# Computing each expert only for the tokens routed to it, in a conv/attention/mixture-of-experts kernel

## The chip, the cores and the metric

One core of one Trainium2 chip. The metric is the device time of one execution in microseconds (us), the median of the runs of a kernel.

## The reference

An input `x` of 2 x 32 x 32 positions with 128 channels passes through three stages, each added to what went in: a group norm and four Mamba scans (rows and columns, both directions), a layer norm and a small attention, and a layer norm and a mixture of experts. The change lies in the last one. `T` = 2048 tokens, `D` = 128, `E` = 8 experts, hidden width 512, the best two experts per token:

```python
logits = xt @ Wr + br                      # (2048, 8)
probs = jax.nn.softmax(logits, axis=-1)
top_p, top_idx = jax.lax.top_k(probs, 2)
weights = top_p / top_p.sum(axis=-1, keepdims=True)
xn = (xt - mu) * jax.lax.rsqrt(var + LN_EPS)
xe = xn[None] * ln_g[:, None, :] + ln_b[:, None, :]
h = gelu(jnp.einsum('end,edh->enh', xe, W1) + b1[:, None, :], approximate=False)
y = jnp.einsum('enh,ehd->end', h, W2) + b2[:, None, :]
sel = jnp.take_along_axis(jnp.transpose(y, (1, 0, 2)), top_idx[:, :, None], axis=1)
out = (weights[:, :, None] * sel).sum(axis=1)
```

All of it is float32.

## The kernel before

The kernel is written engine by engine, with semaphores by hand; each engine runs its own list in order. Tokens are 16 tiles of 128 (`NT`), or 4 chunks of 512 (`NQ`, `CH`).

**The scans** (up to about 880 us). 16 units of 8 steps. For unit `n`, SP writes the rows `xdbl` to DRAM (L267) and loads them back replicated over the partitions, four `b_rep` groups (L254) and four `c_rep` groups (L259), each behind a wait for the group's old reader; the first wait of a unit is for `xdbl` (L266). DVE scans (L651) and multiplies (L636), POOL multiplies (L354, L363), ACT makes exponentials (L483), PE sums states (L901).

**The tail** (from about 880 us). The tokens are assembled in `t_tok`, normalised (L696 on DVE, L539 on ACT), and pass through the attention, whose scores end at L970. Then 64 one-column products (L976) form the experts' biases `b1 + ln_b W1` in `b1_sb` (L748), and POOL scales W1 by `ln_g` (L377). The tokens are normalised again into `xn_tok`, transposed to `xnT` (L950 on PE, L528 on ACT), and 32 products give the router's logits (L983). DVE makes softmax, a rank by comparing every pair of the eight probabilities (L770 to L775; an expert whose rank is under 2 is chosen), and the weights `wsel` (L776 to L779), which are zero for the six experts not chosen.

**The expert loop** (L1004). For each chunk of 512 tokens and each expert, `expand` makes four 128x512 products with `w1_sb` (L992), ACT takes them out with Gelu (L561), `reduce` makes 16 products of 128x128 with `w2_sb` (L1000), and DVE adds `wsel` times the result, and `wsel` times `b2`, to `t_tok` (L793). PE runs `expand` of one expert ahead of `reduce` of the one before. SP writes each finished chunk out (L291). An fp32 product appears in the trace as two passes, so L1000 has 32 records for one expert and chunk.

Of the kernel before, what the change touches and what calls it, by code (L numbers as in the profile page):

```python
# [8 lines left out]
F32 = mybir.dt.float32  # L9

# [35 lines left out]
ADDS = 2 * CH // P  # L46
# [52 lines left out]
def build(nc, x, mh, mv, fc_w, fc_b, afc_w, afc_b, score_w, Wr, br, ln_g, ln_b, W1, b1, W2, b2, out):  # L99
    mam = (mv, mh)  # L100
    bc_dram = nc.dram_tensor("bc_rows", (2, 2 * S, CH), F32).ap()
    with ExitStack() as ctx:
# [28 lines left out]
        b1_sb = sb("b1_sb", [P, NE * HB])  # L131
# [3 lines left out]
        gn = sb("gn", [P, 96])  # L135

# [25 lines left out]
        s_w1, s_w2, b1_ready, s_alog = sem("s_w1"), sem("s_w2"), sem("b1_ready"), sem("s_alog")  # L162
        const_made, conv_scaled, skip_made = sem("const_made"), sem("conv_scaled"), sem("skip_made")
        w1_scaled = sem("w1_scaled")
# [19 lines left out]
        h_ps, h_act, o_ps, o_add, s_out = sem("h_ps"), sem("h_act"), sem("o_ps"), sem("o_add"), sem("s_out")  # L184
# [4 lines left out]
        xn_tok = b_rep[:, 2, :].rearrange("p (n c) -> p n c", c=C)  # L189
        xnT = b_rep[:, 3, :]  # L190
        hT, qT = c_rep[:, 0, :], c_rep[:, 1, :]
        w1_sb = xpad[:, :, :].rearrange("p m c -> p (m c)")[:, 0:NE * HID].rearrange("p (e h) -> p e h", e=NE)
        w2_sb = ring[:, 2:4, :].rearrange("p a c -> p (a c)").rearrange("p (n c) -> p n c", c=C)
        gel = ring[:, 4:6, :].rearrange("p r (h c) -> p r h c", c=CH)
# [14 lines left out]
        cmp_b = xi[:, 1, :, :].rearrange("p a c -> p (a c)").rearrange("p (n e f) -> p n e f", n=NT, e=NE)  # L209

# [19 lines left out]
        def _(sp):  # L230
# [30 lines left out]
            for n in range(UNITS):  # L261
# [25 lines left out]

            out_v = out.rearrange("b h w c -> (b h w) c").rearrange("(q n p) c -> q p n c", p=P, n=CH // P)
            for q in range(T // CH):
                sp.wait_ge(o_add, ADDS * (NE * (q + 1) + 2))  # L290
                sp.dma_start(out_v[q], t_tok[:, 4 * q:4 * q + 4, :]).then_inc(s_out, 16)  # L291
            sp.wait_ge(s_out, 16 * (T // CH))

        @block.gpsimd
        def _(pool):
            steps = [0]

            def link(ins):
# [20 lines left out]
                                    base=-1, pattern=[[1, NE], [-1, NE]], channel_multiplier=0))  # L319

# [53 lines left out]
            pool.wait_ge(s_w1, 16)  # L374
            pool.wait_ge(b1_ready, 1)
            for e in range(NE):
                pool.tensor_scalar(w1_sb[:, e, :], w1_sb[:, e, :], vec[:, ROW_LNG + e:ROW_LNG + e + 1], 1.0,  # L377
                                   ALU.mult, ALU.mult).then_inc(w1_scaled, 1)

        @block.scalar  # L380
        def _(act):
# [169 lines left out]
            empty(14, range(4), xnT)  # L551
# [3 lines left out]
            with act.Fori(0, T // CH) as q:  # L555
                for e in range(NE):
                    for hb in range(HB):
                        act.wait_ge(h_ps, NE * HB * q + HB * e + hb + 1)
                        if hb == 0 and e >= 2:
                            act.wait_ge(o_ps, NE * q + e - 1)  # L560
                        act.activation(gel[:, e % 2, hb, :], bank[hb][:, :], ACT.Gelu,  # L561
                                       bias=b1_sb[:, HB * e + hb:HB * e + hb + 1]).then_inc(h_act, 1)

        @block.vector
        def _(dve):
# [153 lines left out]
            dve.tensor_copy(e_sb[:, :], bank[5][:, 0:NT]).then_inc(o_add, 2 * ADDS)  # L719
            dve.wait_ge(o_add, 2 * ADDS)  # L720
# [7 lines left out]
            for image in range(2):  # L728
                for n in range(half):
# [17 lines left out]
            dve.wait_ge(tail_pe, 14)  # L747
            dve.tensor_tensor(b1_sb[:, :], bank[7][:, 0:NE * HB], vec[:, ROW_B1:ROW_B1 + NE * HB], ALU.add).then_inc(b1_ready, 1)  # L748

            lg = rt[:, 0, :].rearrange("p (n e) -> p n e", e=NE)  # L750
            dve.wait_ge(tail_pe, 19)
# [23 lines left out]
            link(dve.tensor_reduce(rt[:, 5, :], cmp_a.rearrange("p n e f -> p (n e) f"), AX.X, ALU.add))  # L775
            link(dve.scalar_tensor_tensor(rt[:, 6, :], rt[:, 5, :], 2.0, rt[:, 4, :], ALU.is_lt, ALU.mult))  # L776
# [6 lines left out]
            tiles = CH // P  # L783
            with dve.Fori(0, T // CH) as q:
                for e in range(NE):
                    for i in range(2 * tiles):
                        t_n = t_tok.rearrange("p (q n) c -> p q n c", n=tiles)[:, q, i % tiles, :]
                        w_n = wsel[:, :, :].rearrange("p (q n) e -> p q n e", n=tiles)[:, q, i % tiles, e:e + 1]
                        if i == tiles:
                            dve.wait_ge(o_ps, NE * q + e + 1)  # L790
                        dve.wait_ge(o_add, ADDS * (NE * q + e + 2) + i - tiles + 1)
                        src = b2_rep[:, e, :] if i < tiles else bank[4 + e % 2][:, C * (i - tiles):C * (i - tiles) + C]
                        dve.scalar_tensor_tensor(t_n, src, w_n, t_n, ALU.mult, ALU.add).then_inc(o_add, 1)  # L793

        @block.tensor
        def _(pe):
# [176 lines left out]
            pe.wait_ge(s_w1, 16)  # L973
            for e in range(NE):
                for hb in range(HB):
                    ins = pe.matmul(bank[7][:, HB * e + hb:HB * e + hb + 1], w1_sb[:, e, P * hb:P * hb + P],  # L976
                                    vec[:, ROW_LNB + e:ROW_LNB + e + 1], start=True, stop=True)
            ins.then_inc(tail_pe, 1)
# [6 lines left out]
            pe.wait_ge(w1_scaled, NE)  # L985
            pe.wait_ge(s_w2, 16)

            def expand(q, e):
                for hb in range(HB):
                    if e:  # L990
                        pe.wait_ge(h_act, NE * HB * q + HB * (e - 1) + hb + 1)
                    pe.matmul(bank[hb][:, :], w1_sb[:, e, P * hb:P * hb + P], xnT.rearrange("p (q c) -> p q c", c=CH)[:, q, :],  # L992
                              start=True, stop=True).then_inc(h_ps, 1)

            def reduce(q, e):
                pe.wait_ge(h_act, NE * HB * q + HB * (e + 1))
                pe.wait_ge(o_add, ADDS * (NE * q + e + 1))
                for i in range(CH // P):
                    for hb in range(HB):
                        ins = pe.matmul(bank[4 + e % 2][:, C * i:C * i + C], gel[:, e % 2, hb, P * i:P * i + P],  # L1000
                                        w2_sb[:, HB * e + hb, :], start=(hb == 0), stop=(hb == HB - 1))
                ins.then_inc(o_ps, 1)

            with pe.Fori(0, T // CH) as q:  # L1004
                for e in range(NE):
                    expand(q, e)
                    if e:
                        reduce(q, e - 1)
                reduce(q, NE - 1)
# [30 lines left out]
```

## Time and profile before

| | |
|---|---|
| runs of before, median (lowest to highest) | 1165.9 us (1163.51 to 1166.44) |
| the profiled execution, time | 1164.75 us |
| its span, first to last instruction | 1163.0 us |
| mean granted TensorE clock | 0.945 |
| busy: PE, DVE, ACT, POOL | 1017.7, 916.2, 642.5, 810.5 us |

A busy time is the sum over the span; the stages have different limits, so a share over all of it says little. The granted clock is in parts of full speed (2.4 GHz); 0.50 is the lower level, 1.2 GHz.

### The profile page before, as it was taken

The page shows a single profiled execution, that of the slowest core. Times are in us where ns is not written, and L with a number is a line of the kernel's source. Part 1 is how long each engine was busy: PE and PEld are TensorE (multiplying, and loading weights), DVE is VectorE, ACT ScalarE, POOL GpSimd, SP SyncE. Part 2 cuts the span into 40 slices and gives each one's busy share as a digit, 9 for nine tenths or more (in the row PEclk, how much of TensorE's full clock was granted, in tenths as well). Part 3 has the DMA queues.
Part 4 walks back from the last instruction along what each step waited for, and adds up shares of the span by engine and source line. Part 5 has one row for each costly group of instructions (what it writes and reads, how often), then busy time and mean ns, then how long its engine had stood idle before and what let it go on. Part 6 is the DMA issues. An engine that isn't in the chain of part 4 may idle for free.

```text
span 1163.0 us, 9858 instructions
## 1 busy us (share of the span) xinstructions
PE 1017.7 (88%) x3110; PEld 501.7 (43%) x3110; DVE 916.2 (79%) x812; ACT 642.5 (55%) x941; POOL 810.5 (70%) x247
## 2 busy tenths in 40 slices
PE   5758988988998898898888889898676999999998
PEld 4213333333433333343333334333233867676776
DVE  6199999999999999999999999999994453323323
ACT  1465757656675765667576566747442444434342
POOL 3259999999999999999999999999992100000000
PEclk9779999998999999999999989989888689999999
DMA  3434353444435345343534434355440000000000
GB/s 81 198 132 185 143 215 139 156 181 147 185 143 216 128 165 183 147 185 143 214 134 161 183 147 185 137 204 208 174 127 1 1 1 1 9 0 9 0 9 9
DMA packets 28394, 144.89 MB, mean 125 GB/s; under 512 B 4532, under 2 KB 8132, under 8 KB 11972
## 3 DMA queue, kind: packets, MB, share of 16 engines
q1 hardware_dynamic: 27700, 144.37, 33.1%
q8 instruction: 17, 0.28, 0.1%
q10 hardware_dynamic: 656, 0.07, 0.0%
q14 instruction: 21, 0.17, 0.0%
HBM read 142.33 MB, written 2.10 MB: 124 GB/s over the span
## 4 chain that ended last, share of the span: by engine, by line
PE 33%; DVE 27%; POOL 20%; issue 15%; ACT 4%; DMA 1%; DVEq 0%; POOLq 0%; ACTq 0%; SPq 0%
DVE ring L651 19%; POOL ring L363 12%; PE y_ps L1000 10%; PE da_ps L992 10%; DVE ring L636 6%; PE y_ps L901 4%; PE work L854 3%; POOL dt L340 3%; POOL u L343 3%; POOL ring L354 3%; PE work L976 1%; ACT da_ps L483 1%; ACT L430 1%; PE da_ps L802 1%; ACT L434 1%
## 5 line engine op out<-in xcount | busy, mean ns | idle before, releaser
L363 POOL TENSOR_TENSOR ring<-ring,c_rep 128x2048 f32<-128x2048 f32 x128 | 577.3, 4534 | 28.6 <-DVE ring L651 28.5
L651 DVE TENSOR_TENSOR_SCAN ring<-da_ps,ring 128x1024 f32<-128x1024 f32 x256 | 570.7, 2270 | 5.3 <-ACT da_ps L483 5.3
L901 PE MATMUL y_ps<-ring,ident 128*128 128x512 f32 x1024 | 485.4, 620 | 76.2 <-POOL ring L363 76.0
L483 ACT ACTIVATE da_ps<-dt,decay 128x512 f32<-128x512 f32 x512 | 329.9, 681 | 167.2 <-DVE ring L651 166.6
L901 PEld LDWEIGHTS y_ps<-ring,ident 128*128 128x128 f32 x1024 | 196.1, 197 | 355.9 <-issue 228.4
L636 DVE TENSOR_TENSOR ring<-u_ps,b_rep 128x2048 f32<-128x2048 f32 x96 | 217.7, 2268 | 29.2 <-ACT u_ps L460 14.7
L561 ACT ACTIVATE ring<-da_ps,b_sb 128x512 f32<-128x512 f32 x128 | 88.0, 687 | 125.6 <-PE da_ps L992 123.4
L793 DVE SCALAR_TENSOR_TENSOR b_rep<-y_ps,zs,b_rep 128x128 f32 x128 | 36.0, 344 | 147.3 <-PE y_ps L1000 147.3
L354 POOL TENSOR_TENSOR ring<-u,b_rep 128x2048 f32<-128x2048 f32 x32 | 145.4, 4543 | 0.0
L854 PE MATMUL work<-xpad,w_conv 128*128 128x512 f32 x256 | 126.7, 640 | 21.0 <-ACT xi L420 19.5
L1000 PEld LDWEIGHTS y_ps<-ring 128*128 128x128 f32 x1024 | 118.7, 192 | 13.4 <-issue 13.4
L1000 PE MATMUL y_ps<-ring 128*128 128x128 f32 x1024 | 118.8, 275 | 0.0
L992 PE MATMUL da_ps<-b_rep,xpad 128*128 x256 | 117.1, 603 | 0.0
L854 PEld LDWEIGHTS work<-xpad,w_conv 128*128 128x128 f32 x256 | 50.8, 204 | 93.2 <-issue 62.8
L992 PEld LDWEIGHTS da_ps<-b_rep,xpad 128*128 128x128 f32 x256 | 47.5, 194 | 49.4 <-issue 49.4
L340 POOL TENSOR_TENSOR dt<-dt,u 128x1024 f32<-128x1024 f32 x16 | 37.7, 2358 | 30.1 <-ACT u L454 30.1
L460 ACT ACTIVATE u_ps<-u 128x512 f32<-128x512 f32 x32 | 18.9, 590 | 59.5 <-POOL u L343 59.5
L867 PE MATMUL work<-xi,w_x 128*40 128x512 f32 x64 | 33.6, 651 | 18.7 <-ACT xi L430 18.6
L420 ACT ACTIVATE xi<-work,vec 128x512 f32<-128x512 f32 x32 | 21.8, 681 | 48.8 <-PE work L854 48.8
L343 POOL TENSOR_TENSOR u<-dt,xi 128x1024 f32<-128x1024 f32 x16 | 37.6, 2347 | 1.3
L873 PE MATMUL work<-xdbl,dtwT 8*128 8x512 f32 x64 | 36.8, 655 | 1.4 <-ACT u L446 1.4
L377 POOL TENSOR_SCALAR xpad<-xpad,vec 128x512 f32<-128x512 f32 x8 | 5.4, 696 | 45.4 <-DVE b_sb L748 45.4
(147 smaller groups left out, 548.8 us busy)
## 6 DMA issues: line engine op xcount, KB each, us to landing
b_rep<-bc_rows SPq DMA_DIRECT2D x64, 1024.0 KB, 4.6
c_rep<-bc_rows SPq DMA_DIRECT2D x64, 1024.0 KB, 4.6
xpad<-in_L_ffn_W_dram SPq DMA_DIRECT2D x1, 2048.0 KB, 11.0
bc_rows<-xdbl SPq DMA_DIRECT2D x16, 64.0 KB, 1.6
out_dram<-b_rep SPq DMA_DIRECT2D x4, 256.0 KB, 2.3
dt<-in_L_ffn_b_dram SPq DMA_DIRECT2D x1, 512.0 KB, 6.7
ring<-L_conv_mv_in_proj_w_dram SPq DMA_DIRECT2D x1, 256.0 KB, 6.5
ring<-L_conv_mh_in_proj_w_dram SPq DMA_DIRECT2D x1, 256.0 KB, 5.0
```

The lines of the kernel that those rows point to most:

```text
L340: pool.tensor_tensor(dt[:, h, :, :], dt[:, h, :, :], u[:, h, :, :], ALU.add).then_inc(dt_sum, 1)
L343: pool.tensor_tensor(u[:, h, :, :], dt[:, h, :, :], xi[:, h, :, :], ALU.mult).then_inc(u_done, 1)
L354: pool.tensor_tensor(ring[:, step % RING, :].rearrange("p (s t) -> p s t", t=CH), u[:, n % 2, d, :].unsqueeze(1).to_broadcast([P, SG, CH]) ...
L363: pool.tensor_tensor(ring[:, step % RING, :], ring[:, step % RING, :], c_rep[:, g, :], ALU.mult).then_inc(cmul_done, 1)
L483: act.activation(da_ps[:, CH * (2 * p + i):CH * (2 * p + i) + CH], dt[:, n % 2, d, :], ACT.Exp, scale=decay[:, place(n)[0], d, s:s + 1]).t ...
L561: act.activation(gel[:, e % 2, hb, :], bank[hb][:, :], ACT.Gelu, bias=b1_sb[:, HB * e + hb:HB * e + hb + 1]).then_inc(h_act, 1)
L636: dve.tensor_tensor(ring[:, step % RING, :].rearrange("p (s t) -> p s t", t=CH), u_ps[:, :].unsqueeze(1).to_broadcast([P, SG, CH]), b_rep[ ...
L651: dve.tensor_tensor_scan(h, a, h, 0.0, ALU.mult, ALU.add).then_inc(scan_done, 1)
L854: ins = pe.matmul(work[:, :], w_conv[:, m, d, tap, :], tokens(m, back, q, tap), start=(tap == 0), stop=(tap == TAPS - 1))
L901: ins = pe.matmul(y_ps[d][:, :], ident[:, :], ring[:, step % RING, CH * i:CH * i + CH], start=False, stop=(SG * g + i == S - 1))
L992: pe.matmul(bank[hb][:, :], w1_sb[:, e, P * hb:P * hb + P], xnT.rearrange("p (q c) -> p q c", c=CH)[:, q, :], start=True, stop=True).then_ ...
L1000: ins = pe.matmul(bank[4 + e % 2][:, C * i:C * i + C], gel[:, e % 2, hb, P * i:P * i + P], w2_sb[:, HB * e + hb, :], start=(hb == 0), stop ...
```

## The change

Each (token, expert) pair that is chosen gets a *slot*. DRAM holds `slot_rows`, with a region of 2048 + 128 rows for each expert; a row is 128 values and, in a 129th column, the row of `y_rows` to which its result belongs.

- In units 2 to 9, SP fills each region with a pad row, whose destination is past the real ones.
- After the rank, DVE runs a masked scan over the tokens of a partition, PE adds the counts of the partitions below (with a triangle `before` and `ones`), and DVE turns that into `slot_i`, each token's two slots, and into a table of 39 tiles: expert and first row of each. 39 is the most that any routing can need.
- POOL scatters the 16 tiles of normalised tokens twice (first and second choice; ACT makes the second copy), 32 indirect DMAs.
- For each of the 39 tiles, SP gathers 128 consecutive rows at an address read from the table; PE transposes them; DVE copies the tile's expert's weights to a fixed place, scales the rows by `ln_g` and `ln_b` on the way out of PSUM, and later adds `b2`; PE makes 4 products in `expand` and 4 in `reduce`, ACT four Gelus of 128x128; POOL scatters the result to `y_rows`.
- When every result has landed, SP loads both choices of all tokens back (8 DMAs), DVE adds them to `t_tok` with their weights, and SP writes the chunks out.

L976, L748, L377 and the loop at L1004 go. The diff, cut to its core (declarations, views and POOL's index tables are left out):

```diff
+TILES = (2 * T + NE * (P - 1)) // P
 @block.sync
+                if 2 <= n < 2 + NE:
+                    wait(sp, pad_made, 2)
+                    first = (n - 2) * (SPAN + P)
+                    sp.dma_start(slots[first:first + SPAN + P, :].rearrange("(k p) c -> p k c", p=P),
+                                 pad_row[:, :].unsqueeze(1).to_broadcast([P, (SPAN + P) // P, WROW])).then_inc(s_pads, 16)
...
+            sp.wait_ge(tiles_known, 2)
+            sp.wait_ge(s_scatter, 16 * 2 * NT)
+            for k in range(TILES):
+                at = sp.value_load(tab_i[0:1, 1, k:k + 1], min_val=0, max_val=SLOT_ROWS - P)
+                wait(sp, x_turned, k - 3)
+                wait(sp, dest_read, k - 3)
+                sp.dma_start(xs[:, k % 4, :], slots[bass.ds(at, P), :]).then_inc(s_xs[k % 4], 16)
+
+            for i in range(4):
+                sp.wait_ge(s_y[i], 16 * len(range(i, TILES, 4)))
+            for q in range(NQ):
+                for c in range(2):
+                    first = T * c + CH * q
+                    sp.dma_start(y_back[:, q, c, :, :], y_rows[first:first + CH, :].rearrange("(n p) c -> p n c", p=P)
+                                 ).then_inc(s_back[q], 16)
...
 @block.gpsimd
+            for c in range(2):
+                for n in range(NT):
+                    if c and n % 4 == 0:
+                        pool.wait_ge(copied, n // 4 + 1)
+                    pool.indirect_dma_start(
+                        slots[:, :], bass.IndirectOffsetOnAxis(ap=slot_i[:, NT * c + n:NT * c + n + 1], axis=0),
+                        rows[c][:, n, :], None).then_inc(s_scatter, 16)
+            for k in range(TILES):
+                pool.wait_ge(dest_read, k + 1)
+                pool.wait_ge(y_ready, k + 1)
+                pool.indirect_dma_start(
+                    y_rows[:, :], bass.IndirectOffsetOnAxis(ap=idx_i[:, k % 8:k % 8 + 1], axis=0),
+                    y_at[:, k % 4, :], None).then_inc(s_y[k % 4], 16)
...
 @block.scalar
+            for k in range(TILES):
+                act.wait_ge(h_ps, k + 1)
+                act.wait_ge(w_ready, 3 * (k + 1))
+                wait(act, o_ps, k - 1)
+                for hb in range(HB):
+                    act.activation(gel[:, k % 2, hb, :], bank[k % 2][:, P * hb:P * hb + P], ACT.Gelu,
+                                   bias=b1_at[:, k % 3, hb:hb + 1]).then_inc(h_act, 1)
...
 @block.vector
+            link(dve.tensor_scalar(sel, better, 2.0, None, ALU.is_lt))
+            link(dve.tensor_tensor_scan(run, run_mask, chosen, 0.0, ALU.mult, ALU.add))
+            dve.tensor_tensor(earlier, run, chosen, ALU.subtract).then_inc(slots_known, 1)
...
+            def weights(k):
+                expert[k] = dve.value_load(tab_i[0:1, 0, k:k + 1], min_val=0, max_val=NE - 1)
+                wait(dve, o_ps, k - 2)
+                dve.tensor_copy(w1_at[:, k % 3, :], w1_sb[:, expert[k], :]).then_inc(w_ready, 1)
+                dve.tensor_copy(w2_at[:, k % 3, :], w2_sb[:, expert[k], :]).then_inc(w_ready, 1)
+                dve.tensor_copy(b1_at[:, k % 3, :], vec[:, ROW_B1:ROW_B1 + NE * HB].rearrange("p (e h) -> p e h", e=NE)
+                                [:, expert[k], :]).then_inc(w_ready, 1)
+            def slots_in(k):
+                dve.wait_ge(x_turned, k + 1)
+                dve.tensor_scalar(xt_at[:, k % 3, :], bank[2 + k % 2][:, 0:P], scale[:, bass.ds(expert[k], 1)],
+                                  shift[:, bass.ds(expert[k], 1)], ALU.mult, ALU.add).then_inc(x_ready, 1)
+                dve.tensor_tensor(idx_i[:, k % 8:k % 8 + 1], xs[:, k % 4, C:C + 1], spare_row[:, k % 4:k % 4 + 1],
+                                  ALU.min).then_inc(dest_read, 1)
+            def slots_out(k):
+                dve.wait_ge(o_ps, k + 1)
+                if k >= 4:
+                    dve.wait_ge(s_y[k % 4], 16 * (k // 4))
+                dve.tensor_tensor(y_at[:, k % 4, :], bank[4 + k % 2][:, 0:C], b2_rep[:, expert[k], :],
+                                  ALU.add).then_inc(y_ready, 1)
+            for k in range(TILES + 2):
+                if k < TILES:
+                    weights(k)
+                    slots_in(k)
+                if k >= 2:
+                    slots_out(k - 2)
...
 @block.tensor
+            for k in range(TILES):
+                if k + 2 < TILES:
+                    turn_slots(k + 2)
+                if k + 1 < TILES:
+                    expand(k + 1)
+                reduce(k)
```

## Rows read from the trace of the kernel before

**Rows 1.** Busy time by windows: us, then PE, PEld, DVE, ACT, POOL, clock, DMA.

```profile
876.00:932.00 56.00, 45.18 (x207) 35.48 (x206) 25.38 (x121) 20.15 (x37) 7.80 (x9) 0.74 0.00 1
932.00:1160.00 228.00, 227.01 (x1281) 164.05 (x1281) 78.91 (x272) 93.40 (x133) 0.00 (x0) 0.99 0.01 4
```

**Rows 2.** The chain that ended last, from 880 us: start, us, what.

```profile
909.83 13.57 PE work L976 x64
...
923.40 3.53 PE da_ps L950 x16
...
927.60 4.61 PE u_ps L983 x32
...
945.24 3.44 PE da_ps L992 x8
948.67 3.57 PE y_ps L1000 x32
...
1151.86 7.16 PE y_ps L1000 x64
```

**Rows 3.** Timeline of ACT and DVE around the routing: start, us, group.

```profile
920.80 3.19 ACT L539 ACTIVATE b_rep<-b_rep,zs 128x128 f32<-128x128 f32 x8 [0.74 <-DVE zs L691]
...
939.85 1.22 DVE L775 TENSOR_REDUCE u<-xi 128x128 f32<-128x1024 f32 x1
...
941.11 0.29 DVE L776 SCALAR_TENSOR_TENSOR u<-u 128x128 f32<-128x128 f32 x1
...
942.04 0.29 DVE L779 TENSOR_TENSOR zs<-u 128x128 f32<-128x128 f32 x1
...
952.37 1.13 DVE L793 SCALAR_TENSOR_TENSOR b_rep<-y_ps,zs,b_rep 128x128 f32 x4 [4.83 <-PE y_ps L1000]
```

**Rows 4.** DVE's groups by form: busy us, mean ns, idle before.

```profile
L651 DVE TENSOR_TENSOR_SCAN ring<-da_ps,ring 128x1024 f32<-128x1024 f32 x256 | 570.7, 2270 | 5.3 <-ACT da_ps L483 5.3
...
L608 DVE TENSOR_SCALAR xpad<-tT_sb,gn 128x1024 f32<-128x1024 f32 x4 | 3.8, 987 | 0.0
...
L617 DVE COPY w_conv<-da_ps 128x512 f32<-128x512 f32 x3 | 1.9, 682 | 0.0
...
L754 DVE TENSOR_TENSOR u<-u_ps,zs 128x128 f32<-128x128 f32 x1 | 0.3, 292 | 8.6 <-PE u_ps L983 8.6
...
L719 DVE COPY zs<-y_ps 128x16 f32<-128x16 f32 x1 | 0.2, 175 | 7.1 <-PE y_ps L970 7.1
```

**Rows 5.** DMA issues: size, and median us from issue to landing.

```profile
b_rep<-bc_rows SPq DMA_DIRECT2D x64, 1024.0 KB, 4.6
...
xpad<-in_L_ffn_W_dram SPq DMA_DIRECT2D x1, 2048.0 KB, 11.0
bc_rows<-xdbl SPq DMA_DIRECT2D x16, 64.0 KB, 1.6
out_dram<-b_rep SPq DMA_DIRECT2D x4, 256.0 KB, 2.3
```

**Rows 6.** SP's issue of an output DMA: ns min/median/max.

```profile
L291 SPq DMA_DIRECT2D out_dram<-b_rep x4: 372/380/395, 992.1 to 1160.3; - x4
```

**Rows 7.** SP's waits from 60 to 860 us: total us, times, longest.

```profile
SPq L266 <- ACT xdbl L439: 129.3, 14, 10.7
```

**Rows 8.** POOL's groups by form.

```profile
L326 POOL TENSOR_SCALAR ring<-ring,conv_w 128x128 f32<-128x128 f32 x16 | 5.6, 379 | 7.0 <-DMA conv_w<-in_L_conv_mh_conv_w_dram 7.0
```

**Rows 9.** Windows chosen for PE's clock (columns as in rows 1).

```profile
67.00:74.00 7.00, 0.38 (x1) 0.21 (x2) 7.00 (x4) 5.44 (x7) 4.08 (x1) 0.50 0.00 0
...
102.00:109.00 7.00, 4.72 (x11) 1.70 (x10) 5.97 (x4) 3.33 (x6) 6.86 (x4) 0.90 0.47 193
...
151.00:158.00 7.00, 3.70 (x8) 1.44 (x8) 5.94 (x5) 2.25 (x4) 6.86 (x5) 1.00 0.85 335
158.00:165.00 7.00, 6.68 (x12) 2.93 (x13) 7.00 (x4) 3.84 (x7) 7.00 (x2) 0.76 0.31 126
...
910.00:915.00 5.00, 5.00 (x25) 5.00 (x25) 4.48 (x20) 1.50 (x2) 0.00 (x0) 0.50 0.00 0
```

More of the change, by code:

```diff
@@ L372, in _, with counts @@
                     prep(step // 8 + 1)
[L374 to L378, printed above, removed]
+            def counts(to, pattern, base=0, channel=0):
+                return pool.iota(to, pattern=pattern, base=base, channel_multiplier=channel,
+                                 allow_small_or_imprecise_dtypes=True)
@@ new lines, in _ @@
+            pool.wait_ge(cmul_done, STEPS)
+            pool.wait_ge(bu_pool, STEPS // 4)
+            for c in range(2):
+                counts(rows[c][:, :, C], [[P, NT]], T * c, 1).then_inc(dest_made, 1)
+            pool.memset(before, 1.0).then_inc(sort_const, 1)
+            pool.wait_ge(sort_const, 1)
+            pool.affine_select(out=before, in_=before, compare_op=ALU.is_ge, fill=0.0, base=-1, pattern=[[1, P]],
+                               channel_multiplier=-1).then_inc(sort_const, 1)
@@ L550, in _ @@
             normalise(xn_tok, t_tok, 6)
-            empty(14, range(4), xnT)
+            empty(13, range(4), xnT)
             act.wait_ge(tail_dve, 8)
             act.activation(rt[:, 2, :], rt[:, 1, :], ACT.Exp).then_inc(tail_act, 1)
[L555 to L562, printed above, removed]
+            act.wait_ge(norm_dve, NT)
+            act.wait_ge(norm_act, NT)
+            for q in range(NQ):
+                act.activation(rows[1][:, 4 * q:4 * q + 4, 0:C], rows[0][:, 4 * q:4 * q + 4, 0:C],
+                               ACT.Copy).then_inc(copied, 1)
+            for k in range(TILES):
[5 more added lines that the diff above has]
+                                   bias=b1_at[:, k % 3, hb:hb + 1]).then_inc(h_act, 1)
         @block.vector
@@ L780, in _ @@
                                    rt[:, 3, NT:2 * NT].unsqueeze(2).to_broadcast([P, NT, NE]), ALU.mult))
-            dve.wait_ge(s_b2, 16)
[L783 to L793, printed above, removed]
+            dve.wait_ge(tail_pe, 19)
@@ new lines, in _, with small_of @@
+            dve.tensor_copy(slot_i[:, :], slot_f).then_inc(slots_known, 1)
+            def small_of(t):
+                return t[:, 0:NE]
+            link(dve.tensor_copy(small_of(total), bank[5][:, P:P + NE]))
+            link(dve.tensor_tensor(over, small_of(total).unsqueeze(2).to_broadcast([P, NE, 16]), thresh, ALU.is_gt))
+            link(dve.tensor_reduce(small_of(tiles_of), over, AX.X, ALU.add))
+            link(dve.tensor_tensor_scan(small_of(last_tile), ones[:, 0:NE], small_of(tiles_of), 0.0, ALU.mult, ALU.add))
@@ new lines, in _ @@
+            for q in range(NQ):
+                dve.wait_ge(s_back[q], 16 * 2)
+                for c in range(2):
+                    for i in range(4):
+                        n = 4 * q + i
+                        if c:
+                            dve.wait_ge(final, 8 * q + i + 1)
+                        dve.scalar_tensor_tensor(t_tok[:, n, :], y_back[:, q, c, i, :], weight[:, NT * c + n:NT * c + n + 1],
+                                                 t_tok[:, n, :], ALU.mult, ALU.add).then_inc(final, 1)
@@ L1004, in _ @@
[L1004 to L1009, printed above, removed]
+            pe.wait_ge(slots_known, 1)
+            pe.matmul(bank[5][:, 0:P], before, chosen, start=True, stop=False)
+            pe.matmul(bank[5][:, 0:P], ones, earlier, start=False, stop=True)
+            pe.matmul(bank[5][:, P:P + NE], ones, run.rearrange("p (e n) -> p e n", e=NE)[:, :, NT - 1], start=True,
+                      stop=True).then_inc(tail_pe, 1)
@@ new lines, in reduce @@
+            def reduce(k):
+                pe.wait_ge(h_act, HB * (k + 1))
+                wait(pe, y_ready, k - 1)
+                for hb in range(HB):
+                    ins = pe.matmul(bank[4 + k % 2][:, 0:C], gel[:, k % 2, hb, :], w2_at[:, k % 3, C * hb:C * hb + C],
+                                    start=(hb == 0), stop=(hb == HB - 1))
+                ins.then_inc(o_ps, 1)
+            turn_slots(0)
+            turn_slots(1)
+            expand(0)
+            for k in range(TILES):
[4 more added lines that the diff above has]
+                reduce(k)
```

155 lines of the change are left out of this document (117 added, 38 removed).

## The prediction

> **What bounds the kernel now.** I read the table by stages first, then the chain of waits, then the engines' groups by form, the DMA table, and the clock by windows. The stage table splits the tail at 932 us: of the 228 us behind it PE is busy 227, while DVE has 79, ACT 93 and POOL nothing [rows 1]. The reader should see that the expert loop is a pure TensorE stage at full clock (0.99 of 2.4 GHz); what other engines do there costs nothing. The chain shows its beat: one expert on 512 tokens is 3.44 us of expand and 3.57 us of reduce, 7.01 us, 32 times, from 932 to 1159.0 [rows 2]. Every expert is computed for every token and six of eight results get weight zero. Four token tiles share a beat, so a tile of 128 costs PE 1.75 us. The routing (rank ready at 941.07, weights at 942.33 [rows 3]) hides behind the first beats. What follows the loop is 4 us.
>
> Ahead of 932 the kernel is bound elsewhere (DVE, POOL), and the change touches that part only through eight DMAs. So the account is: what replaces 932 to 1163?
>
> **The change, part by part.** *Removed.* 64 expert-bias products, 13.57 us on the chain [rows 2]. Their going does not give that back: the transposes behind them need normalised rows, and ACT ends these only at 923.99 (920.80 + 3.19 [rows 3]), so the last four transposes (0.21 us each at the half clock) end at 924.8 instead of 926.9. Against it, PE idles before, and the 32 router products may run at half clock: 64 passes in 13.57 us are 0.212 us each at granted clock 0.50 [rows 2, 9], 6.8 us in place of 4.61. Minus 2.1 and up to plus 2.2: I take zero, ±2, and keep the rank at 941.07. POOL's eight scalings of W1 went on beside other work: zero.
>
> *Added, hidden.* Eight pad DMAs of 1,096 KB on SP's queue, one in each of units 2 to 9. Output rows of the same 512-byte kind took 2.3 us for 256 KB [rows 5], so about 9.8 us each. They sit ahead of the wait for the next unit's xdbl, where SP stands idle 9.2 us a time (129.3 over 14 [rows 7]); the unit's own b and c loads are issued before them, and DVE and POOL wait for no such load anywhere between 60 and 860 us. Zero; with that cover gone, 8 x 9.8 = 78 us. POOL's index tables and ACT's copies fall in idle time.
>
> *Added, bare: the sort.* Between rank and first scatter, DVE does a comparison (0.29), a scan of 128 elements (0.42, scaling the 1024-element scan of 2.27 above a 0.16 floor [rows 4]) and a subtraction (0.29): 942.2 with gaps of 0.04 [rows 3]. PE then makes six short passes at 0.21, 1.3 us, behind which four old DVE operations hide; then 1.6 us of DVE (three operations of 0.29, a reduction of 256 elements at 0.42, a copy at 0.18). Slots are known at about 945.2; the old loop had PE at its matmuls from 932 on.
>
> *Added, bare: the scatter.* 32 indirect DMAs, one behind another on POOL, all landed before SP may gather. The trace has no DMA on POOL. Bound below: 0.38, both the issue of a DMA on SP [rows 6] and POOL's own 128x128 operation [rows 8]. Above: 2.3, as if POOL were held until 512-byte rows land [rows 5]. Neither is near, so I take the middle, 1.34. 32 x 1.34 + 2.0 to land = 44.9: gathers start at 990.1.
>
> *The tiles.* 39 tiles are fixed, whatever the routing. PE needs 17 passes a tile, 16 x 0.1116 (3.57/32 [rows 2]) + 0.2 = 2.0 us, nearly the old 1.75 for a third of the tiles. DVE needs more: two copies of 128x512 between SBUF tiles. Their nearest row is the SBUF-to-SBUF scaling of 1024 columns at 0.99, or 0.57 for 512; with PSUM as source 0.68 was measured [rows 4]. With the bias copy 0.17, the scaled eviction 0.29, the index 0.17 and the output add 0.29 [rows 4] that is 2.06; gaps 0.18; two hand-overs from PE at 0.13 (952.24 to 952.37 [rows 2, 3]), 0.26. A register load per tile is in no row: nothing at least, 1.6 (the shortest DMA round trip [rows 5]) at most; I take the 0.38 of a queue's own instruction [rows 6]. Sum 2.88, so 2.9 us a tile, from 2.5 to 4.1. ACT's four Gelus at 0.40 (3.19/8 [rows 3]) are 1.6, POOL's scatter 1.34, SP 0.8: all under it. Buffers are three and four deep, so gather (1.6) and scatter land in time. Filling: register load, issue and landing 2.4, transpose, eviction and hops 0.6: 993.1. Then 38 x 2.9 = 110.2: 1103.3. The last tile drains through expand 0.9, Gelu 1.6, reduce 0.9, add and hops 0.8, scatter 1.34 + 2.0: 1110.8.
>
> By the Trainium skill ("DMA: Bandwidth & Descriptors", Latency and other measured facts) a tensor load has a floor of about 0.6 us; as an estimate 2.9 becomes 3.1 and the total 1141. The trace has no such load to agree or not.
>
> *The way back.* 2 MB return from DRAM in eight loads. A 2 MB weight load took 11.0; eight times the 2.3 of 256 KB is 18.4 [rows 5]. The last quarter's eight weighted adds take 2.3. 13.3 to 20.7, I take 17.0: 1127.8. Issue and landing of the last output, 2.7: span 1130.5.
>
> The profiled run of before had 1163.0 of span in 1164.75 of time, so 1132.3; its median, 1165.9, lies 1.15 above that run: **1133 us**, 33 faster, 2.8%. 231 us (932 to 1163) become 198.5: the tiles give back two thirds of the matmuls, and sort, scatter and return cost 58 + 20 us in which PE does nothing.
>
> **Rivals.** *POOL sets the pace (slower).* Price 2.3 an indirect DMA, and POOL's descriptor work cannot overlap DVE's two copies (1.14), so a tile takes 3.4: scatter +30.7, tiles +20, last scatter +1: 1185. For it: 71 such DMAs stand in one queue, and 32 of them have no cover at all. Against: no row of POOL and DVE here shows either waiting for the other's ports. It decides, i.e. ends the gain, from about 2.03 us each on (33 x 0.69 + 38 x 0.27 = 33). The Trainium skill ("SBUF — State Buffer", SBUF: two separate sides) says that fp32 SBUF copies on DVE lock GpSimd out of its port, so that it cannot write descriptors. By that rule alone, at 1.34, a tile would take POOL 2.5, still under 2.9, and the sum stays.
>
> *DVE's sequencer is slower than its arithmetic.* A register load of 1.6 in place of 0.38 makes a tile 4.1: 1179; the gain is gone at 1.25. For: five addresses a tile hang on that register. Against: the old loop's adds, addressed by register, ran at 0.28 apiece (four in 1.13 [rows 3]).
>
> *PE at half clock.* 17 x 0.212 + 0.2 = 3.8 a tile: 1167, no change. PE comes cold out of 50 idle us: with 0.38 busy us in 7 the clock was 0.50 [rows 9]. Against: in stretches with PE busy 4.72 and 3.70 of 7 us it was 0.90 and 1.00, though the one behind them had 0.76 [rows 9]; the tiles would have it busy 2.0 of 2.9.
>
> **How the numbers follow.** 0.3% is 3.5 us, about what this measurement tells from no change. Forecast, DVE sets a tile of 2.4 to 3.5 us and POOL's price is under 2.03: 0.60. POOL's price above: 0.20. Register load: 0.12, half of it still under 1.25. Half clock: 0.08, mostly inside 0.3%. So faster 0.65, same 0.08, slower 0.27. The range holds 8 in 10: below, 0.7 a scatter and 2.4 a tile take off 21 and 19: 1093; above, the POOL rival, 1185. All low bounds together (0.38, 2.3, 13.3) would give 1074. The forecast's own range is 1093 to 1162.
>
> **What the new profile would show.** Right: PE empty from about 942 to 990; POOL's 32 issues at 1.1 to 1.6 us; the first gather near 990; gaps of 2.6 to 3.2 between the tile evictions, with DVE over 70% busy and its waits on PE short; PE clock mostly 1.00; last scatter near 1110; 17 us to the last add. The part before 932 unchanged. Wrong: POOL issues at over 2 us or uneven; DVE idle with no releaser ahead of its copies (register load); DVE waiting on s_y (scatters late); units 2 to 9 longer than units 10 to 15 (pads); a first gather long after the last scatter.

## The result, and the profile after

The changed kernel takes 1098.13 us in the median (1094.59 to 1099.76), the kernel before 1165.81 in the same comparison: a ratio of 0.9419, 95% interval 0.9392 to 0.9446, or 67.7 us less. The forecast was 1133 us, 33 less: the sign is right and the time lies inside the range, but half of the gain was missed. The profiled execution of after is the lowest of its runs, 1094.59 us with a span of 1092.6; its mean granted clock is 0.905, against 0.945 before.

Busy time of after by windows, with the columns of [rows 1] and [rows 9]: us, then PE, PEld, DVE, ACT, POOL, clock, DMA share and GB/s. The first three rows are the sort, the scatter, and the tiles with the return; the fourth is the inside of the tile loop; the last three are the 24 us in which the loop starts.

```profile
932.00:945.00 13.00, 1.45 (x6) 1.36 (x6) 11.76 (x30) 0.00 (x0) 2.15 (x2) 0.50 0.02 6
945.00:990.00 45.00, 2.00 (x8) 1.71 (x9) 3.54 (x12) 1.28 (x1) 29.06 (x30) 0.50 0.16 51
990.00:1092.00 102.00, 81.17 (x657) 75.72 (x655) 64.38 (x258) 44.60 (x156) 37.94 (x39) 0.90 0.29 80
1000.00:1064.00 64.00, 62.77 (x521) 58.45 (x521) 45.19 (x184) 34.80 (x122) 29.70 (x31) 1.00 0.23 65
985.00:993.00 8.00, 5.00 (x22) 4.71 (x23) 3.01 (x12) 1.49 (x6) 0.00 (x0) 0.50 0.20 50
993.00:1001.00 8.00, 7.79 (x64) 7.31 (x63) 4.66 (x19) 4.23 (x16) 2.91 (x3) 0.95 0.16 41
1001.00:1009.00 8.00, 7.79 (x68) 7.31 (x67) 5.58 (x23) 4.38 (x16) 3.89 (x4) 1.00 0.25 70
```

The hole in PE is there as forecast: from 942 to 988 almost nothing but POOL runs. Then comes what was not forecast: inside the tile loop PE, which was put at 2.0 us of each 2.9, is busy 62.77 of 64 us; DVE, which was to be the bound, has 45.19.

The chain of after, from the rank on (start, us, what); it answers to [rows 2]:

```profile
935.46 1.23 DVE u L882
...
941.44 0.89 issue
942.33 1.19 POOL slot_rows L477
...
982.02 2.40 DMA slot_rows<-c_rep,slot_i
...
986.66 1.77 DMA ring<-slot_rows
...
1060.08 0.89 PE y_ps L1185 x8
...
1074.17 2.26 DMA y_rows<-ring,idx_i
...
1078.10 5.33 DMA c_rep<-y_rows
1083.46 5.60 DVE b_rep L973 x21
```

Read as an account against the forecast's span of 1130.5 us, with places from this chain, the timeline and the profile's own end:

| stretch | forecast | after | difference |
|---|---|---|---|
| start to rank (L882 ends) | 941.07 | 936.68 | -4.4 |
| rank to first scatter | 4.1 | 5.65 (942.33) | +1.5 |
| first scatter to first gather's issue | 44.9 | 43.2 (985.50) | -1.7 |
| to the first scaled eviction | 3.0 | 2.7 (988.16) | -0.3 |
| 38 tiles, first scaled eviction to last | 110.2 | 80.8 (1068.97) | -29.3 |
| drain, to the last result landed | 7.5 | 7.4 (1076.43) | -0.1 |
| return and last output | 19.7 | 16.2 (1092.6) | -3.5 |

One term carries three quarters of the miss of 37.9 us: a tile takes 80.8/38 = 2.127 us, not 2.9. Of the first row, 2.8 us lie ahead of the scans' last gate (the row of DVE that starts at 879.41 in after and at 882.22 before). That is no gain that can be told from chance: in the profiled runs of after and its variants, whose head is the same, this gate lies anywhere from 878.5 to 882.7 and the first scatter from 941.2 to 948.4. The median of after lies 3.5 above this run.

### The profile page after: what moved, and what is told of

It reads as the page before. It is cut to its first block, busy times and chain, and to the rows that moved or that the text cites. A ratio compares the mean times of both kernels' runs of the same rounds, so it can differ in the third digit from the quotient of the medians.

```text
span 1092.6 us, 8788 instructions
## 1 busy us (share of the span) xinstructions
PE 862.2 (79%) x2435; PEld 404.6 (37%) x2435; DVE 920.1 (84%) x844; ACT 597.0 (55%) x970; POOL 876.9 (80%) x324
## 4 chain that ended last, share of the span: by engine, by line
DVE 36%; POOL 24%; issue 19%; PE 12%; ACT 6%; DMA 2%; DVEq 1%; SPq 0%; POOLq 0%; ACTq 0%
DVE ring L762 23%; POOL ring L434 13%; DVE ring L747 7%; POOL dt L411 3%; POOL ring L425 3%; PE da_ps L1177 3%; POOL slot_rows L477 3%; POOL u L414 3%; PE y_ps L1185 2%; PE work L1035 2%; ACT da_ps L590 1%; PE y_ps L1082 1%; ACT L537 1%; ACT L541 1%; ACT xi L537 1%
## 5 line engine op out<-in xcount | busy, mean ns | idle before, releaser
L672 ACT ACTIVATE ring<-da_ps,ring 128x128 f32<-128x128 f32 x156 | 44.6, 369 | 77.7 <-PE da_ps L1177 77.7
L483 POOL DMA_INDIRECT y_rows<-ring,idx_i x39 | 37.9, 973 | 54.2 <-DVE ring L956 53.7
L477 POOL DMA_INDIRECT slot_rows<-b_rep,slot_i x16 | 15.9, 992 | 68.4 <-issue 68.4
L1170 PE MATMUL da_ps<-ident,ring 128*128 128x128 f32 x39 | 11.2, 287 | 48.7 <-DMA ring<-slot_rows 48.7
L946 DVE TENSOR_SCALAR ring<-da_ps,vec 128x128 f32<-128x128 f32 x39 | 15.8, 405 | 40.1 <-PE da_ps L1170 40.0
L1177 PE MATMUL da_ps<-ring 128*128 128x128 f32 x312 | 45.6, 291 | 1.5
L1185 PE MATMUL y_ps<-ring 128*128 128x128 f32 x312 | 42.0, 278 | 0.3 <-ACT ring L672 0.3
L1177 PEld LDWEIGHTS da_ps<-ring 128*128 128x128 f32 x312 | 39.4, 198 | 6.5 <-DVE ring L946 5.9
L1185 PEld LDWEIGHTS y_ps<-ring 128*128 128x128 f32 x312 | 38.7, 195 | 0.5 <-ACT ring L672 0.5
## 6 DMA issues: line engine op xcount, KB each, us to landing
xpad<-in_L_ffn_W_dram SPq DMA_DIRECT2D x1, 2048.0 KB, 11.2
```

Source lines behind the costliest of these rows:

```text
L477: pool.indirect_dma_start(slots[:, :], bass.IndirectOffsetOnAxis(ap=slot_i[:, NT * c + n:NT * c + n + 1], axis=0), rows[c][:, n, :], None) ...
L672: act.activation(gel[:, k % 2, hb, :], bank[k % 2][:, P * hb:P * hb + P], ACT.Gelu, bias=b1_at[:, k % 3, hb:hb + 1]).then_inc(h_act, 1)
L1177: ins = pe.matmul(bank[k % 2][:, P * hb:P * hb + P], w1_at[:, k % 3, P * hb:P * hb + P], xt_at[:, k % 3, :], start=True, stop=True)
L1185: ins = pe.matmul(bank[4 + k % 2][:, 0:C], gel[:, k % 2, hb, :], w2_at[:, k % 3, C * hb:C * hb + C], start=(hb == 0), stop=(hb == HB - 1))
```

## The experiments

The first question is what paces a tile in after: DVE's list with its register load, PE, or POOL's scatter. The pace below is always the time from the first to the last scaled eviction of DVE, over 38. It holds the start of the loop: in after the first three of the 38 intervals, in which the pipeline fills, partly at the half clock, take 7.6 us together, and from then on a tile takes 2.09. Ratios are against the kernel before, run beside each; 0.001 is 1.17 us, and differences from after are taken between the ratios.

DVE's timeline over one tile of after (start, us, group; in brackets the idle time ahead and what ended it):

```profile
1051.53 0.43 DVE L937 COPY ring<-xpad 128x512 f32 x1 [0.47 <-issue]
1051.87 0.42 DVE L938 COPY ring<-ring 128x512 f32 x1
1052.21 0.16 DVE L939 COPY ring<-vec 128x4 f32 x1
1052.28 0.41 DVE L946 TENSOR_SCALAR ring<-da_ps,vec 128x128 f32<-128x128 f32 x1
1052.60 0.15 DVE L949 TENSOR_TENSOR idx_i<-ring,c_rep 128x1 int32<-128x1 f32 x1
1052.79 0.29 DVE L956 TENSOR_TENSOR ring<-y_ps,dt 128x128 f32<-128x128 f32 x1
1053.55 0.43 DVE L937 COPY ring<-xpad 128x512 f32 x1 [0.47 <-issue]
```

A copy lasts 0.43 us, but the next one starts 0.34 after it. Only one gap stands in this tile: 0.47 us that no other engine ended, ahead of the first copy, where the register load is. The records of DVE's instruction queue for that line (ns min/median/max) show what the gap is made of:

```profile
L935 DVEq TENSOR_LOAD <-tab_i x39: 298/302/560, 946.0 to 1067.5; - x39
L935 DVEq FUSED_REGOPS  x39: 190/190/216, 946.6 to 1067.8; - x39
```

The load takes 0.30 us, all but 0.04 of it beside the add ahead in the chain (0.29); what stands bare is mainly the work on the register behind it, 0.19 us, and the steps between. "The load" below means both together. In about every second tile the add also waits for PE, 14 times and 3.5 us in all from 1000 to 1060.

**The register load, ahead of a wait.** The load of tile k+1 is moved behind the copies of tile k, ahead of the wait for the transpose.

```diff
-                expert[k] = dve.value_load(tab_i[0:1, 0, k:k + 1], min_val=0, max_val=NE - 1)
...
             def slots_in(k):
+                if k + 1 < TILES:
+                    load(k + 1)
                 dve.wait_ge(x_turned, k + 1)
```

> The changed kernel, but DVE loads the expert number of tile k + 1 behind the copies of tile k, while these still run, instead of ahead of its own copies. Nothing else moves. Theory A (DVE sets the pace: its six operations take 1.55 us a tile and the 0.47 us before L937 is the register load, standing bare): a tile falls from 2.09 us to TensorE's floor of about 1.95, so 38 x 0.14 = 5 us faster than the changed kernel, and the idle time before L937 falls under 0.1. Theory B (TensorE sets the pace, the load is hidden behind it): under 1.5 us.

Measured: 1091.71 us, ratio 0.9377 [0.9358, 0.9395], 4.9 us less than after; pace 2.035. Inside the tile loop PE fills up further (columns as above):

```profile
1000.00:1064.00 64.00, 63.42 (x544) 61.05 (x544) 48.09 (x192) 36.59 (x128) 30.72 (x32) 1.00 0.24 67
```

The load cost something, but its whole 0.5 us does not come back. DVE's waits from 1000 to 1060 us (total us, times, longest) show where the rest is. In after the idle time that no other engine ended stands ahead of the first copy:

```profile
DVE ring L937 <- issue: 14.0, 29, 0.8
```

With the load ahead it stands ahead of the scaled eviction, behind the load's new place:

```profile
DVE ring L952 <- issue: 7.9, 29, 0.7
```

So about half of the gap is gone and the other half has moved. The gain is the 5 us that were expected, but not by the gap's falling under 0.1, and the pace stays above PE's floor, which the run without a register gives below.

**Each weight copy twice.** Two more 128x512 copies a tile, to places that nothing reads.

```diff
...
+                dve.tensor_copy(b_rep[:, 1, HID * (k % 3):HID * (k % 3) + HID], w1_sb[:, expert[k], :])
+                dve.tensor_copy(spare[k % 3], w2_sb[:, expert[k], :])
...
```

> The changed kernel with each of DVE's two 128x512 weight copies made twice a tile, the second to a place that nobody reads. Theory A (DVE at 2.02 of 2.09 us): 0.68 us a tile more, less 0.07 of slack: 38 x 0.61 = 23 us slower. Theory B (TensorE sets the pace, DVE has 0.3 us or more of slack): 14 us or less. If the copies kept POOL from its scatters, the mean of L483 would rise from 0.97 us; without that it stays.

Measured: 1108.18 us, 0.9518 [0.9498, 0.9539], 11.5 us more than after; pace 2.464, up by 0.34 and not by the 0.67 that two copies take. DVE's timeline of this kernel:

```profile
1040.69 0.43 DVE L937 COPY ring<-xpad 128x512 f32 x1 [0.47 <-issue]
...
1042.55 0.28 DVE L959 TENSOR_TENSOR ring<-y_ps,dt 128x128 f32<-128x128 f32 x1
1042.74 0.41 DVE L937 COPY ring<-xpad 128x512 f32 x1
...
1044.81 0.29 DVE L959 TENSOR_TENSOR ring<-y_ps,dt 128x128 f32<-128x128 f32 x1 [0.19 <-PE y_ps L1188]
1045.57 0.43 DVE L937 COPY ring<-xpad 128x512 f32 x1 [0.47 <-issue]
```

The load now stands bare in every second tile only: behind an add that had to wait for PE, and not behind one whose operand was ready. So the added copies partly cover a load that was idle time before. The size lies inside what one of the theories on record allowed, but the timeline shows another cause, a third account: DVE sets the pace in this kernel, and the load is hidden as often as DVE's queue has work left. The run with both edits, below, tests it.

The sign that was named for copies that hold POOL up appears too: the mean of POOL's result scatters is 1.121 us, 0.973 in after.

```profile
L483 POOL DMA_INDIRECT y_rows<-ring,idx_i x39 | 43.7, 1121 | 61.1 <-DVE ring L959 60.5 <-issue 0.5
```

Single scatters take up to 1.44 us, 0.47 more than the shortest and about as long as one copy more. It sets no pace here, since POOL's idle time still ends with DVE (60.5 of 61.1 us).

**The first two expand products twice.**

```diff
-                for hb in range(HB):
+                for hb in (0, 1, 0, 1, 2, 3):
```

> The changed kernel with the first two of the four expand products of a tile made twice (same result): 4 more passes, 0.45 us of TensorE a tile. Theory B (TensorE sets the pace): 38 x 0.45 = 17 us slower. Theory A (DVE sets it, TensorE has 0.1 to 0.2 us of slack): 9 to 13 us.

Measured: 1109.05 us, 0.9515 [0.9501, 0.953], 11.2 us more; pace 2.426. Four more passes are 4 x 0.1116 = 0.45 us a tile, and 0.30 arrive: PE had about 0.15 us a tile to spare. Inside the loop PE is at 63.64 of 64:

```profile
1000.00:1064.00 64.00, 63.64 (x564) 62.95 (x563) 40.02 (x158) 30.75 (x108) 26.75 (x26) 1.00 0.19 55
```

**Sixteen more scatters, of 64 rows.** They go to another tensor, and the gathers wait for them too.

```diff
...
+            for n in range(NT):
+                pool.indirect_dma_start(
+                    other[:, :], bass.IndirectOffsetOnAxis(ap=slot_i[0:P // 2, NT + n:NT + n + 1], axis=0),
+                    rows[1][0:P // 2, n, :], None).then_inc(s_scatter, 16)
```

> The changed kernel with 16 more indirect DMAs behind the 32, each of 64 rows instead of 128, into another DRAM tensor that nobody reads; the gathers wait for them too. Price per DMA, whatever its rows: 16 x 1.26 = 20 us slower. Price per row: 16 x 0.63 = 10 us or a little more.

Measured: 1112.04 us, 0.9559 [0.954, 0.9578], 16.3 us more; pace 2.118, as in after. POOL's timeline where the whole scatters end and the halves begin:

```profile
980.82 0.96 POOL L478 DMA_INDIRECT slot_rows<-c_rep,slot_i  x1 [0.30 <-issue]
982.08 0.90 POOL L482 DMA_INDIRECT other_rows<-c_rep,slot_i  x1 [0.30 <-issue]
983.29 0.90 POOL L482 DMA_INDIRECT other_rows<-c_rep,slot_i  x1 [0.30 <-issue]
```

A scatter of 128 rows occupies the queue for 0.96 + 0.30 = 1.26 us, one of 64 rows for 0.90 + 0.30 = 1.20. The price is one per DMA; half the rows save 0.06 us. In the trace, first scatter to first gather grows from 43.2 to 62.2, by 19.0 us = 16 x 1.19; that and the 16.3 us of the ratios lie nearer to the 20 that was expected of a price per DMA than to the 10 of a price per row.

**Both: copies twice, load ahead.** If the load hid behind the doubled copies, taking it out of the way must bring the kernel of the doubled copies back to DVE's bare arithmetic.

```diff
...
+                dve.tensor_copy(b_rep[:, 1, HID * (k % 3):HID * (k % 3) + HID], w1_sb[:, expert[k], :])
+                dve.tensor_copy(spare[k % 3], w2_sb[:, expert[k], :])
...
+                if k + 1 < TILES:
+                    load(k + 1)
```

> The load one tile ahead (as in e1) together with both weight copies made twice (as in e2). e2 cost only 11 us, because the register load stood bare in every second tile alone. Theory C (the load and DVE's operations add up only where DVE's queue has run empty): with the load ahead DVE is bound by its operations, 1.55 + 0.68 = 2.23 us a tile against 2.46 in e2, so 6 to 9 us faster than e2. Rival: e2's pace came from its hand-overs with TensorE; then no change to e2.

Measured: 1101.39 us, 0.9446 [0.9432, 0.9461], 8.4 us under the kernel with the doubled copies alone; pace 2.148. Behind the first three intervals a tile takes 2.14 us in place of 2.43, which is 10 us over the other 35. DVE's timeline, one whole tile:

```profile
1041.79 0.42 DVE L936 COPY ring<-xpad 128x512 f32 x1
1042.12 0.42 DVE L938 COPY b_rep<-xpad 128x512 f32 x1
1042.46 0.42 DVE L939 COPY ring<-ring 128x512 f32 x1
1042.80 0.42 DVE L940 COPY ring<-ring 128x512 f32 x1
1043.13 0.17 DVE L941 COPY ring<-vec 128x4 f32 x1
1043.20 0.41 DVE L955 TENSOR_SCALAR ring<-da_ps,vec 128x128 f32<-128x128 f32 x1
1043.52 0.15 DVE L958 TENSOR_TENSOR idx_i<-ring,c_rep 128x1 int32<-128x1 f32 x1
1043.72 0.29 DVE L965 TENSOR_TENSOR ring<-y_ps,dt 128x128 f32<-128x128 f32 x1
1043.93 0.42 DVE L936 COPY ring<-xpad 128x512 f32 x1
```

No gap is left, and the starts give each operation's real price: 0.335 us for a copy, 0.07 for the bias, 0.32, 0.20 and 0.21 for the rest. Without the two spare copies that is 1.47 us a tile. The third account holds.

**Experts without a register.** The expert of tile k is the constant k % 8: no load and no computed address on DVE, and work of the same kind and size. It leaves out the routing of DVE's operands, so most rows meet a wrong expert.

```diff
-                expert[k] = dve.value_load(tab_i[0:1, 0, k:k + 1], min_val=0, max_val=NE - 1)
+                expert[k] = k % NE
```

> The changed kernel with the expert of tile k fixed to k modulo 8 in DVE's instructions: no register load and no register address on DVE (SP still gathers by the table, so most rows are worked on by a wrong expert). It shows what a tile costs without the load: DVE's operations are 1.55 us and TensorE's 17 passes 1.9. Theory A: TensorE takes over at 1.95 to 2.0 us a tile, so 5 to 7 us faster than the changed kernel, hardly better than the load one tile ahead (2.00 to 2.04 in e1 and e7). Rival (e1 still pays for the load, DVE is the bound throughout): towards 1.7 us a tile, 15 us faster.

Measured: 1090.26 us, 0.9357 [0.934, 0.9375], 7.2 us under after; pace 1.935. Inside the loop PE has no idle time at all, and DVE waits for it in every tile (the second fence, waits from 1000 to 1060: total us, times, longest):

```profile
1000.00:1064.00 64.00, 64.00 (x576) 64.00 (x576) 47.74 (x204) 38.71 (x136) 32.47 (x34) 1.00 0.24 69
```

```profile
DVE ring L956 <- PE y_ps L1185: 14.8, 31, 0.5
```

So 1.935 us is PE's floor for a tile as the pace counts it (1.90 behind the first three intervals, which is 17 passes of 0.1116), and what the register costs in after is 2.127 - 1.935 = 0.19 us a tile; the rest of the load is time in which PE has its own work.

**Copies under the scatters.** Sixty linked 128x512 copies on DVE, each waiting for the one before, under POOL's scatters (the 4th to the 26th of 32 in the trace), to see whether one engine holds up the other.

```diff
+            for i in range(60):
+                at = HID * (i % 4)
+                link(dve.tensor_copy(b_rep[:, 1, at:at + HID], w2_sb[:, i % NE, :]))
```

> The changed kernel with 60 copies of 128x512 on DVE, one after another, from about 947 us on, under POOL's 32 scatters and with results that nobody reads; they end before the first gather. If copies between SBUF tiles keep POOL from building descriptors, a scatter takes up to 0.42 us more while they run: 24 x 0.42 = 10 us slower and L477 means of 1.4 us; e2's L483, 1.12 for 0.97, speaks for a part of that. Without such a lock: 0, L477 at 0.96.

Measured: 1099.42 us, 0.9429 [0.9411, 0.9447], not told apart from after. POOL's timeline under the copies:

```profile
955.99 1.21 POOL L477 DMA_INDIRECT slot_rows<-b_rep,slot_i  x1 [0.30 <-issue]
...
960.36 0.96 POOL L477 DMA_INDIRECT slot_rows<-b_rep,slot_i  x1 [0.30 <-issue]
```

Scatters under the copies take between 0.96 and 1.22 us, where most of after's take 0.96; from the first one's start to the last one's end the 32 take 42.45 us in place of 40.65, 1.8 more. The copies' mean goes from 0.42 to 0.48. The two do touch, here at a few per cent of the stage.

**Each pad DMA twice**, the second behind the first's landing.

```diff
-                if 2 <= n < 2 + NE:
+                for again in range(2 if 2 <= n < 2 + NE else 0):
+                    wait(sp, s_pads, 16 * (2 * (n - 2) + again))
...
```

> The changed kernel with every pad DMA made twice, the second after the first has landed, so that SP is held some 24 us in each of units 2 to 9. If pads are hidden with room to spare: within 2 us of the changed kernel. If the cover is used up by one: up to 8 x 12 = 96 us slower, and DVE or POOL waits for b_rep or c_rep loads appear.

Measured: 1098.81 us, 0.9419 [0.94, 0.9438]: the ratio of after to the last digit. SP's waits from 60 to 860 us in this kernel:

```profile
SPq L328 <- DMA slot_rows<-pad_row: 88.4, 8, 11.3
SPq L315 <- ACT xdbl L547: 56.2, 6, 10.9
```

In after the second of these is 125.0 in 14 waits, much like the 129.3 of [rows 7]. SP stood 88.4 us for the pads, and its old waits for ACT and DVE shrank; 43.0 us of waiting for its own `xdbl` rows are new. DVE and POOL still wait for no load there. The cover is real.

**The bias products put back**, with a result that nothing reads. The loops make 32 products; the 64 of the kernel's description and the forecast are their passes in the trace, as the router's 32 are the passes of 16 products.

```diff
...
+            for e in range(NE):
+                for hb in range(HB):
+                    pe.matmul(bank[7][:, HB * e + hb:HB * e + hb + 1], w1_sb[:, e, P * hb:P * hb + P],
+                              vec[:, ROW_LNB + e:ROW_LNB + e + 1], start=True, stop=True)
```

> The changed kernel with the 64 one-column products (the old L976) put back on TensorE at their old place; nobody reads their results. By the prediction's step their going gave back up to 2.1 us and cost up to 2.2 through the clock, net zero; the two traces show 58.9 us from the last gate to the rank before and 57.3 after. So this is 1 to 2 us slower than the changed kernel by the traces, 0 by the prediction; 13.6 if the products were on the path in full.

Measured: 1097.30 us, 0.9418 [0.9405, 0.9431], as after: what their removal gave back is too little for the ratios to tell. From the last gate to the end of the rank its trace has 58.88 us, after 57.27 and before 58.85. But the other profiled variants, where the products are gone as in after, have either 57.0 to 57.3 us there (five) or 60.0 to 60.1 (four). Most of the difference, 2.2 of 2.7 us, is the clock of PE under the router's products. Windows of these in after, and in the kernel of the doubled expand products (columns as above):

```profile
923.05:927.81 4.76, 4.75 (x32) 4.67 (x32) 0.00 (x0) 1.25 (x1) 0.00 (x0) 0.76 0.00 0
```

```profile
926.71:933.71 7.00, 6.99 (x32) 6.89 (x32) 0.00 (x0) 1.24 (x1) 0.00 (x0) 0.50 0.00 0
```

With the products in place the traces have 4.61 us (before) and 4.97 (this run). So a run without them is 1.6 us quicker or 1.2 slower here, by the clock of the router's products.

**Load ahead and the return on two queues.** The better version found: the load ahead of the wait, four of the eight return loads issued by ACT, and SP's first address read before it waits for the scatters.

```diff
...
-                for c in range(2):
+                for c in range(1):
                     first = T * c + CH * q
...
+                act.dma_start(y_back[:, q, 1, :, :], y_rows[first:first + CH, :].rearrange("(n p) c -> p n c", p=P)
+                              ).then_inc(s_back[q], 16)
```

> The load one tile ahead, and the way back split: SP loads the first choices, ACT the second ones, four DMAs each, in place of eight on SP; and SP reads its first address ahead of its wait for the scatters. e1 was 5.6 us faster than the changed kernel. Of the 7.3 us between the last landing and DVE's first add, the second quarter of the issues falls away: 1 to 2 us; the first address 0.5. So 7 to 8 us faster than the changed kernel, about 1089. Rival: the eight loads are bound by what they move, then as e1.

Measured: 1089.74 us (1087.64 to 1094.91), 0.9358 [0.9335, 0.938], the lowest ratio with every token at its own experts, though its interval overlaps that of the load alone. The chain of its end:

```profile
1074.11 4.39 DMA c_rep<-y_rows
...
1078.52 7.70 DVE b_rep L990 x29
```

The first load lands in 4.39 us, but the 32 weighted adds behind it now run back to back and set the end; from the last result's landing to the end the trace has 15.8 us for 16.2, where 1 to 2 us had been expected of the two queues.

## Why the prediction was right in its direction and wrong in its size

**The step that failed is the tile's cost: "Sum 2.88, so 2.9 us a tile".** Its terms beside what DVE's starts show (after's tile at 1051.53, and, for the add, the tile of the doubled copies with the load ahead):

| term | forecast | measured |
|---|---|---|
| two copies | 1.14 | 0.68 |
| bias copy, scaled eviction, index, add | 0.92 | 0.07 + 0.32 + 0.19 + 0.21 = 0.79 |
| gaps | 0.18 | 0, since starts count them |
| register load with its register work | 0.38 | 0.55 (add to next copy 0.76, less 0.21) |
| hand-overs from PE | 0.26 | 0.11 (what is left of 2.127; some 0.04 of it is the start of the loop, 2.127 for 2.09) |

Two mis-sizings make it. A copy was priced from a row of another kind (the 1024-column scaling of [rows 4], halved above a floor of 0.16) at 0.57, where its own row has 0.43. And durations of rows were summed, with gaps on top, though the record of every operation but the index runs 0.08 us or more past the start of the next: 0.43 in the row is 0.34 in the queue. Of the 0.75 us too much a tile, the two copies are 0.46, gaps and small operations 0.31, hand-overs 0.15; the load was 0.17 too cheap. Times 38 this is the 29 us. The time lies inside the range by luck: the low end was made of 0.7 us a scatter and 2.4 a tile, and the runs show 1.26 and 2.127, a tile under even the 2.3 of the lowest sum.

The Trainium skill states twice the rate for an fp32 copy that stays in SBUF (VectorE: DVE Perf Modes, The perf-mode tier table), and 1.0417 ns a column plus some 75 ns an instruction in a full queue (Vector Engine (DVE) Microarchitecture Reference, Measured stream behaviour on trn2). As an estimate from both, 512 columns take 256 x 1.0417 + 75 = 342 ns. The trace agrees: 0.34 from start to start.

With DVE's list so short, the bound moved to where the forecast had not put it. DVE with its bare load and PE are within 0.2 us of each other, and either one's extra work shows: 0.34 of 0.67 added on DVE, 0.30 of 0.45 added on PE. "DVE over 70% busy" was right in the number (45.19 of 64) and "waits on PE short" too, but the evictions stand 1.9 to 2.3 us apart and not 2.6 to 3.2, and the load's gap ahead of the copies, a sign of being wrong on the list, is there; that PE would be busy 62.77 of 64 was not seen, though the same paragraph had put PE at 2.0 us a tile.

**The register load** was a rival at 1.6 us, with the gain gone at 1.25. It is 0.55 us with the register work behind it. The load's own records last 0.30 us in the median. The Trainium skill's floor of about 0.6 us (DMA: Bandwidth & Descriptors, Latency and other measured facts), which the prediction weighed, is twice that, so here the measurement decides. The rest of the rival's argument, adds by register, showed no cost: eviction and add take 0.32 and 0.21 us from start to start with it and 0.32 and 0.20 without.

**POOL as the pace** was the slower rival, at 2.3 us a DMA and no gain from 2.03 on. The price is 1.26; 1.34 was taken as the middle of two far ends with no row for it, so that it came near is luck; the scatter stage came out 1.7 us shorter than forecast. In after's tile loop POOL waits for DVE (idle 53.7 of 54.2 us ahead of L483), as its group shows:

```profile
L483 POOL DMA_INDIRECT y_rows<-ring,idx_i x39 | 37.9, 973 | 54.2 <-DVE ring L956 53.7 <-issue 0.5
```

The rule that DVE's fp32 copies shut GpSimd out (the Trainium skill, SBUF — State Buffer, SBUF: two separate sides) shows here in part: 0.96 grows to at most 1.22 us under linked copies, and to as much as 1.44, by about one copy, with four copies a tile. Others beside the same copies stay at 0.97, and why is not shown. In after the result scatters stay between 0.957 and 0.987 us, so this kernel does not feel it.

**The half clock** was the rival at no change. PE starts again at 987.47; the window from 985 to 993 us has a clock of 0.50 (1.2 GHz), the next 8 us 0.95, then 1.00. So the half clock is confined to the first tiles: filling and clock together cost about 1.4 us (7.6 for three tiles of 2.09). The argument from [rows 9] was not put to the test, as PE is busy almost without a break and not 2.0 of 2.9.

**The sort** took 5.65 us after the rank for 4.1 forecast, 0.89 of it an issue ahead of POOL's first scatter. **The removed products** gave back nothing in the median, inside the 0 ± 2 that was taken, and by the steps forecast: the transposes wait for the normalised rows and end only a little earlier, and the router's products ran at the half clock in four of the ten profiled kernels without the bias products (7.0 us, 6.8 forecast). **The pads** cost nothing, and twice the pads cost nothing either, although one landed in 12.0 us and not 9.8. DMA issues of after (KB each, median us to landing), beside [rows 5]:

```profile
slot_rows<-pad_row SPq DMA_DIRECT2D x8, 1096.5 KB, 12.0
...
c_rep<-y_rows SPq DMA_DIRECT2D x8, 256.0 KB, 5.1
```

**The return** was 16.2 us for 19.7. Eight loads were costed as a transfer of 17 us in a row; they overlap (issued within 4.4 us, each landing after 3.0 to 6.0), and what follows the first landing is mainly DVE's 32 adds.

What stays open: what the 0.30 us between two of POOL's DMAs consists of; whether fewer, larger scatters could carry the same rows, which was not tried; which scatters lose time under copies; why the router's products have the lower clock in some runs; and why the scans' last gate moves by 4 us between runs with the same head.

## What to carry to other kernels

Price a queue of short operations by the distance from one start to the next, taken from rows of the same kind of operand, and not by the sum of the rows' durations: here a row of the wrong kind and the overlaps made 29 us together. When the sum says that one engine sets the pace at 2.9 and the next stands at 2.0, forecast also the floor that the second one gives. A register load is worth placing ahead of a wait, where the queue reaches it while its engine still has work; that was worth 5 us of 1098, and behind two short copies it hid only half of the gap.

## What the runs showed of the hardware

- An indirect DMA costs POOL's queue 0.96 us and 0.30 us to the next for 128 rows of 516 bytes, and 0.90 and 0.30 for 64: a price per DMA. Its rows land about 2.3 us after the issue.
- An operation's record on DVE runs on past the start of the next: 0.42 us of record for 0.335 us of queue (128x512, fp32, SBUF to SBUF); the 128x128 add from PSUM 0.29 for 0.21.
- A register load on DVE takes 0.30 us by its own record, with 0.19 us of register work behind it. It leaves 0.47 us of visible idle time ahead of the next copy in after, 7.9 us in 29 tiles in place of 14.0 behind the two copies, and none behind four copies, where DVE is the bound.
- Indirect DMAs on POOL under linked fp32 copies on DVE take 0.96 to 1.22 us in place of 0.96, 1.8 us more over the stage; with four copies a tile they take 0.97, 1.08 or 1.44.
